# Moving the gather and normalisation of the experts' second batch into the attention's preparation

**Profile.** The page is one execution under the profiler, slowest core; times in us unless marked ns, Lnnn a source line. Parts: engine busy times, 40 slices in busy tenths (PEclk is TensorE's granted clock), DMA queues, the critical chain, the costliest instruction groups (busy, mean ns, idle before and its releaser), DMA issues. The chain is left out here.

```text
span 971.0 us, 15910 instructions
## 1 busy us (share of the span) xinstructions
PE 765.1 (79%) x5742; PEld 365.2 (38%) x5759; DVE 589.7 (61%) x1198; ACT 517.0 (53%) x1137; POOL 179.4 (18%) x269
## 2 busy tenths in 40 slices
PE   2899999989554999934670379999999999999744
PEld 1455665634222877722330012322323232332422
DVE  4465665633552333625550678988889898993286
ACT  1544443425441445531230038888888888889664
POOL 3012122110137205045240100110000011100010
PEclk9999999999765999975885559999999999999957
DMA  9100000000243122110013110010111101000001
GB/s 315 41 1 1 1 1 2 1 1 0 81 140 115 48 93 64 34 42 18 22 57 129 76 59 35 10 75 28 57 46 40 67 26 76 3 2 2 1 1 43
DMA packets 32028, 44.99 MB, mean 46 GB/s; under 512 B 3488, under 2 KB 26656, under 8 KB 30032
## 3 DMA queue, kind: packets, MB, share of 16 engines
q1 hardware_dynamic: 29248, 37.75, 11.4%
q0 software_dynamic: 2560, 4.41, 1.6%
q10 hardware_dynamic: 144, 1.81, 0.5%
HBM read 31.43 MB, written 12.32 MB: 45 GB/s over the span
## 5 line engine op out<-in xcount | busy, mean ns | idle before, releaser
L1777 DVE TENSOR_REDUCE sa_NM<-ps 128x1 f32<-128x1024 f32 x256 | 301.0, 1217 | 73.5 <-PE ps L1660 71.3
L1740 ACT ACTIVATE sa_PR<-ps 128x512 f32<-128x512 f32 x512 | 270.2, 599 | 52.4 <-PE ps L1678 50.6
L1678 PE MATMUL ps<-sa_QS,sa_KS 75*32 75x512 bf16 x2048 | 159.1, 386 | 11.9 <-DMA sa_QS<-sa_MT 9.5
L1689 PE MATMUL ps<-sa_PR,sa_VG 128*32 128x512 f32 x1024 | 133.5, 597 | 0.3 <-ACT sa_PR L1740 0.2
L1659 PE MATMUL ps<-sa_KS,sa_QS 64*128 64x512 bf16 x256 | 94.4, 408 | 49.7 <-PEq L1398 36.4
L1660 PE MATMUL ps<-sa_KH,sa_QH 64*128 64x512 bf16 x256 | 94.4, 408 | 0.0
L1678 PEld LDWEIGHTS ps<-sa_QS,sa_KS 75*32 75x32 bf16 x2048 | 43.7, 94 | 113.8 <-ACT sa_PR L1740 61.5
L1659 PEld LDWEIGHTS ps<-sa_KS,sa_QS 64*128 64x128 bf16 x256 | 22.1, 94 | 144.9 <-issue 89.6
L1267 DVE TENSOR_TENSOR ex_h<-ex_sg,ps 128x352 f32<-128x352 f32 x46 | 23.9, 518 | 74.0 <-ACT ex_sg L1130 69.5
L302 PE MATMUL ps<-WA,ATT 128*128 128x128 f32 x48 | 14.5, 423 | 58.1 <-ACT ATT L261 30.5
L1611 POOL CAST sa_MP<-sa_NM 128x16 bf16<-128x16 f32 x16 | 3.1, 195 | 239.1 <-DVE sa_NM L1777 239.1
(11 more groups left out here) (284 smaller groups left out, 1293.3 us busy)
## 6 DMA issues: line engine op xcount, KB each, us to landing
sa_QS<-parts_q SPq DMA_DIRECT2D x24, 192.0 KB
sa_KS<-parts_k SPq DMA_DIRECT2D x24, 192.0 KB
sa_QH<-parts_q SPq DMA_DIRECT2D x16, 192.0 KB
sorted_x<-ex_zeros SPq DMA_DIRECT2D x2, 1472.0 KB, 14.6
sorted_y<-ex_ys SPq DMA_DIRECT2D x46, 64.0 KB
WE<-pack_b SPq DMA_DIRECT2D x2, 1408.0 KB, 8.3
WC<-pack_c SPq DMA_DIRECT2D x1, 1924.5 KB, 8.8
WA<-pack_a ACTq DMA_DIRECT2D x1, 1766.0 KB, 7.1
```

The costliest lines, as they stand in the source:

```text
L1678: ins = pe.matmul(ps[32 * c:32 * (c + 1), bank(n), :], KS[0:KR, g % NQ, kc // 4, h, k:k + 32], QS[0:KR, g % NQ, u % 2, h, :], start=True, ...
L1689: ins = pe.matmul(ps[32 * h:32 * (h + 1), PV, :], VG[:, (u // 2) % 2, kc, h, :], PR[:, kc % 2, h, :], start=(kc == 0), stop=(kc == KC - 1) ...
L1740: act.activation(PR[:, kc % 2, h, :], ps[:, bank(n), :], ACT.Exp, scale=SCALE).then_inc(ring_used, 1)
L1777: dve.tensor_reduce(NM[:, v % 2, x:x + 1], ps[:, 2 * (t % 2):2 * (t % 2) + 2, :].rearrange("p b n -> p (b n)"), AX.X, ALU.max, negate=True ...
```

**Timings so far.**

| | us |
|---|---|
| median of 3 runs (lowest to highest) | 972.6 (971.92 to 974.66) |
| the profiled execution, its time | 972.75 |
| the profiled execution, its span | 971.0 |
| PE busy | 765.1 |
| DVE busy | 589.7 |
| ACT busy | 517.0 |
| POOL busy | 179.4 |

**Task.**

```python
def experts(x, router_w, Wg, Wu, Wd):          # E = 8, I = 352, TOP_K = 2
    xf = x.reshape(-1, H)
    top_vals, top_idx = top_k(xf @ router_w.T, 2)
    top_w = softmax(top_vals, -1)
    ...
    h = silu(xf @ Wg[e].T) * (xf @ Wu[e].T)
    y = h @ Wd[e].T
    return sum over the two chosen experts of top_w * y

def attention(x, ...):                         # 16 heads of 8
    ct_q = x @ Wd_q_w + Wd_q_b
    query = heads(ct_q @ Wu_q_w + Wu_q_b) + heads(rope(ct_q @ Wq_r_w + Wq_r_b))
    ct_kv = x @ Wd_kv_w + Wd_kv_b
    key = heads(ct_kv @ Wu_k_w + Wu_k_b) + heads(rope(x @ Wk_r_w + Wk_r_b))
    value = heads(ct_kv @ Wu_v_w + Wu_v_b)
    return softmax(query @ key.T / scale) @ value @ Wo_w + Wo_b
```

**Modification.** The zeroing of the sorted rows in DRAM moves from the experts' stage to the first layer. The first scatter is issued after two of the four residual sums of the first norm, not after all four. The gather and combination of the second batch, and its normalisation, move from the experts' stage and the start of the preparation into the preparation, after blocks 0 and 1; the gathered rows go to the space of the experts' weights. In blocks 0 and 1 the rests and third parts are computed by VectorE. The stacks of groups 0 and 1 are both issued after blocks 0 and 1 are stored.

```diff
+class Chosen:
...
+        self.after = WE[:, :, :].rearrange("p e i -> p (e i)")[:, 0:self.PC * D].rearrange("p (c d) -> p c d", d=D)
+
+    def gather(self, pool, b, GY):
+        pool.wait_ge(self.y_stored[b], 16 * self.NT)
+        for c in range(self.PC):
+            pool.indirect_dma_start(GY[:, c, :], None, self.sorted_y[b],
+                                    bass.IndirectOffsetOnAxis(self.POS[:, b, c:c + 1], 0)).then_inc(self.gathered[c // (self.PC // 2)], 16)
+
+    def combine(self, dve, chain, j, GY, Y, y_stat):
+        dve.wait_ge(self.gathered[j % 2], 16 * (self.PC // 2) * (j // 2 + 1))
...
+    def residual(self, pool, j):
+        g = slice(4 * j, 4 * j + 4)
+        self.at_least(pool, "factors", 2 * j + 2)
+        self.at_least(pool, "xp_ready", 4 * j + 4)
+        pool.tensor_tensor(self.X[:, g, :], self.XP[:, g, :], self.shift[:, g, :].to_broadcast([P, 4, D]),
+                           ALU.add).then_inc(self.sems["x_ready"], 1)
...
@@ first_layer, SyncE, after the loads of the experts' weights
+                    sp.wait_ge(pool_init, 7)
+                    for b in range(2):
+                        sp.dma_start(chosen.sorted_x[b].rearrange("(p k) d -> p k d", p=P),
+                                     zeros[:, :].unsqueeze(1).to_broadcast([P, chosen.NT, D])).then_inc(loaded_c, 16)
...
@@ experts, GpSimd
-                n0.gpsimd(pool)
...
-                scatter(0)
-                scatter(1)
-                gather(0)
-                gather(1)
+                n0.residual(pool, 0)
+                n0.residual(pool, 1)
+                scatter(0)
+                n0.residual(pool, 2)
+                n0.residual(pool, 3)
+                n0.at_least(pool, "x_ready", NJT)
+                scatter(1)
+                chosen.gather(pool, 0, GY)
+                n1.residual(pool, 0)
+                n1.residual(pool, 1)
...
@@ experts, VectorE
                 n1.xn_by_vector(dve, 1)
-                combine(2)
-                combine(3)
-                y_stat.wait_all(dve)
...
@@ experts, SyncE
-                sp.wait_ge(made, 1)
-                for b in range(2):
-                    sp.dma_start(sorted_x[b].rearrange("(p k) d -> p k d", p=P), zeros[:, :].unsqueeze(1).to_broadcast([P, NT, D])).then_inc(loaded_c, 16)
...
-                for b in range(2):
-                    sp.wait_ge(y_stored[b], 16 * NT)
+                sp.wait_ge(y_stored[0], 16 * NT)
...
@@ second_attention, GpSimd
-                    n1.gpsimd(pool)
...
+                    ones(0)
+                    chosen.gather(pool, 1, chosen.after)
+                    for n in range(1, NQ):
+                        ones(n)
                     pool.wait_ge(rows_set, 1 + NQ)
+                    n1.residual(pool, 2)
+                    n1.residual(pool, 3)
...
-                    for u in range(2 * NJ):
+                    for u in range(NJ, 2 * NJ):
...
@@ second_attention, TensorE: block 2 is turned and projected down after block 1's values
-                        if 0 < j < NJ - 1:
-                            pe.wait_ge(ct_ready, j + 1)
-                            n1.turn(pe, j + 1)
-                            n1.at_least(pe, "evac", j + 2)
-                        if j + 1 < NJ:
+                        if j == 2:
+                            pe.wait_ge(ct_ready, 3)
+                            n1.turn(pe, 3)
+                            n1.at_least(pe, "evac", 4)
+                        if j in (0, 2):
                             down(j + 1)
...
+                        if j == 1:
+                            n1.turn(pe, 2)
+                            n1.at_least(pe, "evac", 3)
+                            down(2)
...
@@ second_attention, ScalarE
+                        if j == 2:
+                            for k in (2, 3):
+                                n1.deviation_y(act, k)
+                            for k in (2, 3):
+                                n1.deviation_x(act, k)
+                            for k in (2, 3):
+                                n1.xnt_of(act, k, XNT)
+                                compressed(k)
...
@@ second_attention, VectorE
-                    for j in (2, 3):
-                        n1.factors_y(dve, j)
-                    for j in (2, 3):
-                        n1.sum_x(dve, j)
-                    for j in (2, 3):
-                        n1.factors_x(dve, j)
-                        n1.xn_by_vector(dve, j)
+                    def normalised():
+
+                        for j in (2, 3):
+                            chosen.combine(dve, chain, j, chosen.after, Y, n1.y_stat)
+                        for j in (2, 3):
+                            n1.factors_y(dve, j)
+                            n1.sum_x(dve, j)
+                        for j in (2, 3):
+                            n1.factors_x(dve, j)
+                            n1.xn_by_vector(dve, j)
+
+                    def rests(j):
+
+                        for u in (2 * j, 2 * j + 1):
+                            dve.wait_ge(first_part, u + 1)
+                            wait(dve, split, u - 1)
+                            dve.tensor_tensor(rest[:, u % 2, :], qk[:, u % 2, :], SPL[:, j % 2, u % 2, 0, :],
+                                              ALU.subtract).then_inc(rest_ready, 1)
+                        for u in (2 * j, 2 * j + 1):
+                            dve.wait_ge(second_part, u + 1)
+                            dve.tensor_tensor(SPL[:, j % 2, u % 2, 2, :], rest[:, u % 2, :], SPL[:, j % 2, u % 2, 1, :],
+                                              ALU.subtract).then_inc(split, 1)
+
                     for j in range(NJ):
+                        if j == 2:
+                            normalised()
...
+                        if j < 2:
+                            rests(j)
...
@@ second_attention, SyncE
                         if j == 1:
                             sp.wait_ge(parts_out[0], 16 * 6)
                             sp.wait_ge(parts_out[1], 16 * 6)
-                            sp.wait_ge(rows_set, 1 + NQ)
-                            stack(sp, 0)
-                            stack_halves(sp, 0)
-                    stack(sp, 1)
-                    stack_halves(sp, 1)
+                            for g in range(2):
+                                sp.wait_ge(rows_set, 2 + g)
+                                stack(sp, g)
+                                stack_halves(sp, g)
```

More of the change, by code:

```diff
@@ L112, in build @@
         ATT = sb("ATT", [P, TT, D])
+        zeros = sb("zeros", [P, D])
+        chosen = Chosen(nc, sb, sem, WE)
         n0 = norm(0, ctx, (0, 1, 2, 3), places=(Y, ATT))
@@ L118, in build @@
         first_layer(nc, sem, w, ident, idb, ps, X, Y, n0, epsc, WA, WB, packA, packB, x_in, mem,
-                    loaded_a, loaded_b, loaded_x, WE, offB)
+                    loaded_a, loaded_b, loaded_x, WE, offB, zeros, chosen, loaded_c)
         WC = sb("WC", [P, nC])
@@ L122, in build, with __init__ @@
         XNT = sb("XNT", [P, TOK])
-        experts(nc, sem, w, ident, ps, XNT, Y, n0, n1, y_statistics(1), loaded_b, WE, WC, packC, loaded_c)
-        second_attention(nc, sem, w, ident, idb, ps, XNT, Y, ATT, n1, n2, loaded_c)
+        experts(nc, sem, w, ident, ps, XNT, Y, n0, n1, y_statistics(1), loaded_b, WE, WC, packC, loaded_c, chosen)
+        second_attention(nc, sem, w, ident, idb, ps, XNT, Y, ATT, n1, n2, loaded_c, chosen)
         channel_mix(nc, sem, w, ident, ps, XNT, Y, n2, norm, y_statistics(3), out)
+class Chosen:
+    HT = TT // 2
+    PC = TOPK * HT
+    NT = PC + E - 1
+    def __init__(self, nc, sb, sem, WE):
+        self.POS = sb("ex_POS", [P, 2, self.PC], U32)
+        self.w1, self.w2 = sb("ex_w1", [P, TT, 1]), sb("ex_w2", [P, TT, 1])
+        self.sorted_x = [nc.dram_tensor("sorted_x%d" % b, [self.NT * P, D], F32, kind="Internal").ap() for b in range(2)]
+        self.sorted_y = [nc.dram_tensor("sorted_y%d" % b, [self.NT * P, D], F32, kind="Internal").ap() for b in range(2)]
+        self.y_stored, self.gathered = ([sem("ex_%s%d" % (n, b)) for b in range(2)] for n in ("y_stored", "gathered"))
+        self.after = WE[:, :, :].rearrange("p e i -> p (e i)")[:, 0:self.PC * D].rearrange("p (c d) -> p c d", d=D)
[6 more added lines that the diff above has]
+        dve.wait_ge(self.gathered[j % 2], 16 * (self.PC // 2) * (j // 2 + 1))
+        for t in range(4 * j, 4 * j + 4):
+            c = TOPK * (t % self.HT)
+            n = chain.add(dve.tensor_scalar(GY[:, c, :], GY[:, c, :], self.w1[:, t, :], None, ALU.mult))
+        for t in range(4 * j, 4 * j + 4):
+            c = TOPK * (t % self.HT)
+            dve.wait_ge(chain.sem, n - 3 + t % 4)
+            m = chain.add(dve.scalar_tensor_tensor(out=Y[:, t, :], in0=GY[:, c + 1, :], scalar=self.w2[:, t, :], in1=GY[:, c, :],
+                                                   op0=ALU.mult, op1=ALU.add))
+        dve.wait_ge(chain.sem, m)
+        y_stat.block(dve, Y, j)
```

(64 more changed lines are left out.)

7 lines of the change are left out of this document (1 added, 6 removed).

**After the run.** The edit saved 3.3% of the run time.

| | us |
|---|---|
| after, median of 4 runs (lowest to highest) | 943.58 (942.2 to 945.66) |
| before, measured beside it, median of 4 runs | 973.63 (971.92 to 979.56) |
| ratio, with its 95% interval | 0.9673 (0.9644 to 0.9701) |
| the profiled execution after: its time, its span | 942.2, 940.1 |

The kernel is 30.1 us faster by the medians. The forecast was 44.2 us, to 928 in a range of 917 to 940, so the time lies above the range.

What follows compares the result with a forecast made beforehand. Where the change acts, latency and one queue were taken to bound the kernel, not an engine. Scatter 5.5, experts' end 25.3 and preparation 13.4 sum to 44.2 us off 972.6, so 928 us, between 917 and 940.

Steps and rivals of the forecast that it cites:

- this step: End of the experts' stage: its last remaining work ends at 423.2, so 25.3 us go before the attention starts.
- the end of the preparation: Attention's preparation: takes 79.7 us instead of 93.1, 13.4 less, so the main loop starts near 498 instead of 542.5.
- the stacks of two groups drain meanwhile: Attention's preparation: both groups' stack transfers drain during the combinations, normalisation and last two blocks, with no time added.
- the last stores: End of the attention's preparation: the stores after the last two blocks take about 5 us.
- slow case: Preparation's queue: 24 stack transfers and last 12 stores at 2.53 us each end near 541; kernel about 974; slower: chance 0.02.
- The scatter: First batch, ahead of the experts: issued before the moved residual sums, it lets the experts start 5.5 us earlier.
- The first two blocks: Start of the attention's preparation: about 30 us instead of 38, with the gather fitting beside them.
- The combinations and the normalisation: Attention's preparation, between the first two and last two blocks: two combinations and the normalisation take about 20 us.
- The last two blocks: Attention's preparation, after the normalisation: the last two blocks take 24.7 us, as before.
- The main loop stays: Attention's main loop and the channel mixing after it: no change in time.

**Why the prediction was wrong.**

The main cause of the gain was named. The gather of the second batch and its combinations left the end of the experts' stage, where only GpSimd and VectorE worked and TensorE stood idle from 422 to 449 us, and went into the attention's preparation, the gather beside its first two blocks. The stretch before the change (length, busy time of PE, PEld, DVE, ACT and POOL, granted clock, DMA share, GB/s):

```profile
422.00:449.00 27.00, 0.00 (x0) 0.00 (x0) 7.34 (x37) 0.00 (x0) 15.21 (x16) 0.56 0.16 41
```

With the gather and the combinations alone put back, the kernel took 970.82 us and its ratio to the kernel before was 0.9945 instead of 0.9673: 26.5 us of the gain of 31.8 us by the ratios. The prediction asked 25.3 us for this step; the preparation started 25.7 us earlier, at 423.68 instead of 449.38.

The main cause of the miss is the end of the preparation. The prediction had "the stacks of two groups drain meanwhile", at no cost, and about 5 us for the last stores, a size for which it gave no row. That step failed: the main loop started 21.3 us after the last split, and these 16.3 us more are all of the 15.6 us by which the time came out above 928. The stack transfers of the second group, which copy rows just stored for the main loop, now lay ahead of the last stores. A group's twelve transfers carry 1920 KB. At the 80 GB/s that the trace shows while they drain (busy share 0.19 to 0.20), a group needs 24.6 us (1.97 MB / 80 GB/s), two groups 49 us: by this estimate from the first issue at 453.4 to about 503, ten microseconds past the last split at 492.8. The stores use more engines than the stacks do, so that a part of each waits on the few that are still busy. The estimate does not say how the rest of the time, from 503 to the loop at 514.1, divides between stores and stacks. The same rate could be read before the change, from the stretch of 536 to 540 us:

```profile
536.00:540.00 4.00, 0.00 (x0) 0.00 (x0) 0.00 (x0) 0.00 (x0) 0.00 (x0) 0.50 0.19 81
```

The prediction's sum gave the drain no price, and its slow case priced it by issue times and not by bytes over rate.

That it is the drain, on three of the 16 DMA engines, was shown from three sides:

- With the second group's stacks moved into the main loop the loop started 4.7 us after the last split instead of 21.3, and the kernel took 928.58 us.
- With the last stores issued from ScalarE's queue instead, past the stacks, the loop still started at 513.40 and the kernel took 941.82 us.
- With bytes, transfers and order kept and only the outermost dimension of the preparation's stack transfers raised from three to eight, the engines' busy share rose from 0.2 to 0.5, the loop started 4.7 us after the last split, and the kernel took 926.12 us. The order of reading the rows changed with it, which no run parts from the number of engines.

The other steps, point by point:

- The scatter, issued after two of the residual sums instead of four, was to start the rest of the stage 5.5 us earlier: it started 0.4 us earlier, and at the end of the experts' stage nothing of it is left (its last work ends at 423.41, before at 423.20). The order of the work did what it should, since the scatter now starts 0.9 us after its places are ready and not 5.5. But the places of the rows, which it needs, were ready 4.2 us later. Of this, 2.4 us come from the first layer, where the granted clock stood at 0.58 from 44 to 52 us in this execution; two kernels with the same first layer did not show it, and there the scatter started at 280.1 and 280.4, a gain of 2.7 to 3.0. The forecast took the part as if nothing before it would shift. Putting the zeroing back into the experts' stage changed nothing (944.3 us), and the clock fell in the first layer all the same (0.66 from 44 to 48 us), so the zeroing is not the cause; what is stays open. Another 1.3 us lie in one VectorE instruction, told below, and the last 0.5 us elsewhere in the routing before the places.
- The first two blocks, 30 us forecast: 25.1. The combinations and the normalisation, 20 forecast: 15.3. Both were over-priced; neither 30 nor 20 had been worked out from rows.
- The last two blocks, 24.7 us forecast as the time between two splits before the change: 28.7. VectorE had block 2's first product 7.1 us after block 1's split before (494.58 and 487.49), and waited 11.2 us for it now: TensorE stood idle until 462.0 and had to turn both blocks and project them down first, until 470.6, at a granted clock of 0.50 that lasted until about 474. Of the 4.0 us the clock's late return accounts for about 1.6 by a comparison: here it was back at 1.00 some 12 us after the normalisation's end, and in two kernels where it was back within 8 us the two blocks took 27.0 and 27.1.
- Together these three made 69.1 us instead of 74.7, so the last split came at 492.8, against 493.3 by the forecast, though the preparation's start was 5 us late. That was luck: the errors cancelled up to that point.
- "The main loop stays": from its start to the end the kernel took 426.0 us instead of 428.5. The small transfers of the maxima landed within 5.7 us instead of 8.0, and from 20 to 40 us into the loop the granted clock was 0.69 instead of 0.58. That this comes from the second group's stacks, which no longer ran beside the loop's start, is not tested.
- The prediction's slow case, in which the queue issues the 24 stack transfers and the last 12 stores at 2.53 us each, gave 974 us. It named the backlog and mis-priced it: measured were 35.1 us for the issue of the 24 stack transfers, 1.46 each, and 20.1 us for the last 12 stores, 1.67 each. It also put it to the queue alone, and issued from another queue the stores landed no earlier. The backlog belonged in the likeliest case.

**What to carry to other kernels.**

When work is moved off a chain, price the next limiter in its own unit: for a queue of DMAs, bytes over the rate that the profile shows for that very shape, against the time until somebody waits behind them. A busy share that stands at a small fraction of 16 while a queue stalls is a reason to look at the transfers' shape: here other dimensions alone raised the rate. And a faster background transfer can cost more than it gives where small transfers on the critical path run beside it: the same edit gave 16.7 us in the preparation and cost 21.3 us in the loop.

**What the runs showed of the hardware.**

- Many stack transfers in a row with an outermost dimension of three (two in some) keep about three DMA engines busy in all (share 0.19 to 0.20, 78 to 82 GB/s), with eight about eight (0.50 to 0.55, 139 to 164 GB/s). The rate rose less than the number of engines, 1.7 to 2 times against 2.7.
- Stores that spread over many engines (share up to 0.71) waited for stacks on three of them, also from another issuing queue: the stage ended 11.4 us after the last issue from ScalarE's queue, where 2.0 us were enough with the second group's stacks moved into the loop.
- With the faster stacks in the main loop, a 12 KB transfer on TensorE's path took up to 8.6 us, and the granted clock fell from 1.00 to 0.66 in the stretch in which TensorE was busy 6.42 of 10 us. The loop took 21.3 us more, and 2.7 with three outermost again inside it; how the loss divides between the waits and the clock is not shown.
- VectorE instructions with two inputs in SBUF end late when a GpSimd tensor_tensor runs beside them. At the start of the experts' stage four scalar_tensor_tensor of 128x128 took 349 ns each by the median before the change (first row below); after it the last took 1641 ns (the longest in the second row) and ended 0.16 us after GpSimd's residual sum, which ran from 263.22 to 264.25. That sum started 1.55 us into the stage before and 1.28 us after, because a memset ahead of it is gone. The same 2.47 us for the four show in every experiment. No run moved that sum alone, so this cause is read from the times and not tested.

```profile
L217 DVE SCALAR_TENSOR_TENSOR Y<-Y,r_rstd,X x4: 346/349/376, 259.6 to 260.4; 128x128 f32<-128x128 f32 x4
```

```profile
L254 DVE SCALAR_TENSOR_TENSOR Y<-Y,r_rstd,X x4: 346/364/1641, 261.9 to 262.8; 128x128 f32<-128x128 f32 x4
```

The preparation shows the same more clearly. A tensor_tensor of VectorE takes 0.69 us, but 1.41 us where one of GpSimd is under way when it starts, and it then ends 0.55 us after that one (488.69 and 488.14). In the kernel before it takes 1.36 us in three such places and 0.89 us in a fourth, and ends 0.55 us after GpSimd's in all four. Rows of the kernel after:

```profile
484.38 0.69 DVE L1577 TENSOR_TENSOR sp_qk<-sp_r,ATT 128x512 f32<-128x512 f32 x1
...
486.99 1.15 POOL L1433 TENSOR_TENSOR sp_SPL<-sp_rest,sp_SPL 128x512 bf16<-128x512 f32 x1
...
487.28 1.41 DVE L1577 TENSOR_TENSOR sp_qk<-sp_r,ATT 128x512 f32<-128x512 f32 x1
```

The Trainium skill, "SBUF — State Buffer", section "🔬 SBUF: two separate sides", says that VectorE with two SBUF inputs and a GpSimd instruction that reads SBUF exclude each other for a whole instruction. The trace agrees in the preparation, with 1.41 us instead of 0.69. At the start of the experts' stage it agrees in the end of the held instruction only, since that one is recorded as starting 0.45 us before the sum.
